# Low-rank dt, B and C of a Mamba layer in one product of 160 columns, with a new step table

## The diff under test

The low-rank part, B and C are made in one product per token block, with `xs` as stationary side and the 160 columns of `w_x` moving. ACT copies both parts out of the bank, PE turns the low-rank part with two transposes into the same bank, and ACT copies it again into `dt_lr`. The separate product for B and C and its semaphore are gone. The tables move too: one group goes from step 8 to step 21, so that steps 6 to 9 hold no group, and most of the other pieces move by one or more steps.

```diff
--- before.py
+++ after.py
@@ -369,27 +369,27 @@
     RING = 3
     NEG = -1e9
     QS = 30
-    PER_STEP = (0, 1, 2, 0, 1, 1, 0, 0, 1, 0, 1, 0, 1, 2, 2, 1, 1, 1, 1, 1, 0, 1, 1, 2, 1, 1, 2, 1, 2, 2, 1, 1)
-    OUT_AT = (0, 0, 3, 3, 4, 7, 7, 7)
-    SILU_AT = 4
+    PER_STEP = (0, 1, 2, 0, 1, 1, 0, 0, 0, 0, 1, 0, 1, 2, 2, 1, 1, 1, 1, 1, 0, 2, 1, 2, 1, 1, 2, 1, 2, 2, 1, 1)
+    OUT_AT = (0, 0, 3, 3, 4, 7, 8, 8)
+    SILU_AT = 5
     FX_AT = 6
     DT_AT = (9, 11)
-    ONE_AT = 13
-    CORR_AT = 18
-    Z_AT = (10, 10, 12, 12, 14, 15, 17, 17)
-    RES_AT = 6
+    ONE_AT = 14
+    CORR_AT = 16
+    Z_AT = (10, 10, 11, 12, 14, 16, 18, 18)
+    RES_AT = 5
     XNORM_AT = 12
-    XN_AT = (12, 14)
-    XHI_AT = (14, 16)
-    XLO_AT = (14, 18)
-    NORM_AT = 13
+    XN_AT = (13, 15)
+    XHI_AT = (14, 18)
+    XLO_AT = (15, 18)
+    NORM_AT = 14
     U_AT = (18, 18)
-    LG_AT = 20
+    LG_AT = 21
     ROUTE_AT = 24
     X_AT = (19, 21, 23, 27)
-    BC_AT = 21
-    CT_AT = 25
-    GATE_AT = 23
+    TURN_AT = 7
+    CT_AT = 23
+    GATE_AT = 27
     DTX_AT = (27, 28, 29, 29)
     SPLIT_EARLY = ((19, 21, 23, 25), (0, 2, 4, 8))
     ALONE = 6
@@ -441,6 +441,7 @@
         t2 = sb("la_t2", [P, DI, T])
         xs = sb("la_xs", [P, DI, T])
         dt_lr = sb("la_dt_lr", [P, T])
+        lowrank = dt_lr[:].rearrange("p (j r) -> p j r", j=TJ)
         bc_tok = sb("la_bc_tok", [P, 2, TJ, 2 * NS])
         c_t = sb("la_c_t", [NS, T])
         dt = sb("la_dt", [P, 2, DI, T])
@@ -507,8 +508,9 @@
         conv_step = sem("la_conv_step")
         xs_ready = sem("la_xs_ready")
         fx_filled = sem("la_fx_filled")
+        lowrank_copied = sem("la_lowrank_copied")
+        lowrank_turned = sem("la_lowrank_turned")
         dtlr_ready = sem("la_dtlr_ready")
-        bc_filled = sem("la_bc_filled")
         bc_ready = sem("la_bc_ready")
         ct_filled = sem("la_ct_filled")
         ct_ready = sem("la_ct_ready")
@@ -653,12 +655,11 @@
 
         BANK_FX = next_group(0, FX_AT)[1] % 2
         BANK_DT = tuple((next_group(0, DT_AT[k // 2])[1] + k) % 2 for k in range(4))
-        BANK_BC = next_group(0, BC_AT)[1] % 2
         BANK_CT = next_group(0, CT_AT)[1] % 2
-        AFTER_FX, AFTER_BC, AFTER_CT = (step_with_group(s) for s in (FX_AT, BC_AT, CT_AT))
+        AFTER_FX, AFTER_CT = (step_with_group(s) for s in (FX_AT, CT_AT))
         AFTER_DT = tuple(step_with_group(s) for s in DT_AT)
         THEN_DT = step_with_group(AFTER_DT[1])
-        assert sum(PER_STEP[DT_AT[0]:DT_AT[1] + 1]) == 1 and PER_STEP[AFTER_DT[1]] == 1 and not PER_STEP[FX_AT]
+        assert sum(PER_STEP[DT_AT[0]:DT_AT[1] + 1]) == 1 and PER_STEP[AFTER_DT[1]] == 1 and not sum(PER_STEP[FX_AT:TURN_AT + 1])
 
         split_steps = ([(-2, s) for s in SPLIT_EARLY[0]] + [(-1, s) for s in SPLIT_EARLY[1]]
                        + [(0, i * STEPS // SPLIT_MID) for i in range(SPLIT_MID)])
@@ -1124,15 +1125,16 @@
                     A.activation(res[:, j], res[:, j], ACT.Identity, scale=res_ln[:, 0, bass.ds(m * TJ + j, 1)],
                                  bias=res_ln[:, 1, bass.ds(m * TJ + j, 1)]).then_inc(res_scaled, 1)
 
-            def place_dt_lr(m):
+            def place_fx(m, slot):
                 act.wait_ge(fx_filled, m + 1)
                 after(act, lgt_filled, m - 2)
+                fx = ps_q[:, BANK_FX, 0:TJ * WX].rearrange("p (j n) -> p j n", j=TJ)
+                A.activation(lowrank, fx[:, :, 0:R], ACT.Copy).then_inc(lowrank_copied, 1)
+                A.activation(bc_tok[:, slot], fx[:, :, R:], ACT.Copy).then_inc(bc_ready, 1)
+
+            def place_dt_lr(m):
+                act.wait_ge(lowrank_turned, m + 1)
                 A.activation(dt_lr[:], ps_q[:, BANK_FX, 0:T], ACT.Copy).then_inc(dtlr_ready, 1)
-
-            def place_bc(m, slot):
-                act.wait_ge(bc_filled, m + 1)
-                A.activation(bc_tok[:, slot].rearrange("p j n -> p (j n)"), ps_q[:, BANK_BC, 0:TJ * 2 * NS], ACT.Copy)\
-                    .then_inc(bc_ready, 1)
 
             def place_c(m):
                 act.wait_ge(ct_filled, m + 1)
@@ -1228,9 +1230,9 @@
                     if s == SILU_AT and real(b + 1):
                         silu_x(b + 1)
                     if s == FX_AT + 1 and real(b + 1):
+                        place_fx(b + 1, 1 - slot)
+                    if s == TURN_AT + 1 and real(b + 1):
                         place_dt_lr(b + 1)
-                    if s == BC_AT + 1 and real(b + 1):
-                        place_bc(b + 1, 1 - slot)
                     if s == CT_AT + 1 and real(b + 1):
                         place_c(b + 1)
                     for k in range(4):
@@ -1668,13 +1670,22 @@
                 after(pe, ct_ready, m)
                 if real(mg):
                     after(pe, added, GROUPS * mg + ng - 1)
-                for i in range(DI):
-                    if first(m, 0):
-                        pe.wait_ge(xs_ready, i + 1)
-                    elif i == 0:
-                        pe.wait_ge(xs_ready, DI * (m + 1))
-                    last = M(ps_q[:, BANK_FX, 0:T], w_x[:, i, 0:R], xs[:, i], start=(i == 0), stop=(i == DI - 1))
+                for j in range(TJ):
+                    for i in range(DI):
+                        if first(m, 0) and j == 0:
+                            pe.wait_ge(xs_ready, i + 1)
+                        elif i == 0 and j == 0:
+                            pe.wait_ge(xs_ready, DI * (m + 1))
+                        last = M(ps_q[:, BANK_FX, j * WX:(j + 1) * WX], xs[:, i, j * P:(j + 1) * P], w_x[:, i],
+                                 start=(i == 0), stop=(i == DI - 1))
                 last.then_inc(fx_filled, 1)
+
+            def turn_lowrank(m):
+                pe.wait_ge(lowrank_copied, m + 1)
+                pe.wait_ge(bc_ready, m + 1)
+                for j in range(TJ):
+                    last = turn(ps_q[:, BANK_FX, j * P:(j + 1) * P], lowrank[:, j], ident[:])
+                last.then_inc(lowrank_turned, 1)
 
             def fill_dt(m, k, mg, ng):
                 pe.wait_ge(dtlr_ready, m + 1)
@@ -1686,16 +1697,6 @@
                     c = 2 * k + i
                     last = M(ps_q[:, BANK_DT[k], i * T:(i + 1) * T], w_dt[:, c * P:(c + 1) * P], dt_lr[:], start=True, stop=True)
                 last.then_inc(dt_filled, 1)
-
-            def fill_bc(m, mg, ng):
-                pe.wait_ge(soft_arg, 16 * (m + 1))
-                if real(mg):
-                    after(pe, added, GROUPS * mg + ng - 1)
-                for j in range(TJ):
-                    for i in range(DI):
-                        last = M(ps_q[:, BANK_BC, j * 2 * NS:(j + 1) * 2 * NS], xs[:, i, j * P:(j + 1) * P], w_x[:, i, R:],
-                                 start=(i == 0), stop=(i == DI - 1))
-                last.then_inc(bc_filled, 1)
 
             def turn_c(m, slot, mg, ng):
                 pe.wait_ge(bc_ready, m + 1)
@@ -1781,8 +1782,6 @@
                         pe.wait_ge(soft_arg, 16 * (b + 1) + 12)
                     if s == THEN_DT and real(b + 1):
                         pe.wait_ge(soft_arg, 16 * (b + 2))
-                    if s == AFTER_BC and real(b + 1):
-                        pe.wait_ge(bc_ready, b + 2)
                     if s == AFTER_CT and real(b + 1):
                         pe.wait_ge(ct_ready, b + 2)
                     for m, g in groups_at(b, s):
@@ -1792,8 +1791,8 @@
                             project_out(b - 1, i)
                     if s == FX_AT and real(b + 1):
                         fill_dt_lr(b + 1, *next_group(b, s))
-                    if s == BC_AT and real(b + 1):
-                        fill_bc(b + 1, *next_group(b, s))
+                    if s == TURN_AT and real(b + 1):
+                        turn_lowrank(b + 1)
                     if s == CT_AT and real(b + 1):
                         turn_c(b + 1, 1 - slot, *next_group(b, s))
                     for k in range(4):
```

## What the kernel has to compute

```python
xs = silu(conv)                       # 256 x 1024
dBC = xs @ W_x.T                      # 256 x 160
dt_lr = dBC[..., :128]
Bm = dBC[..., 128:144]
Cm = dBC[..., 144:]
dt = softplus(dt_lr @ W_dt.T + b_dt)  # 256 x 1024
dA = exp(dt[..., None] * A)
dBx = dt[..., None] * Bm[:, :, None, :] * xs[..., None]
h = dA_t * h + dBx_t                  # scan over the tokens
y_t = einsum('bdn,bn->bd', h, C_t)
```

## The kernel as it stood

| | before |
|---|---|
| median of 3 runs | 3336.85 us (3334.26 to 3343.86) |
| the profiled execution | 3339.85 us, span 3338.1 us |
| PE busy | 3014.3 us, 90% |
| DVE busy | 2815.2 us, 84% |
| ACT busy | 2359.9 us, 71% |
| POOL busy | 1960.4 us, 59% |
| PE in the slices of the layer stage | 9 tenths or more in nearly all |
| products for the low-rank dt (L1676), per image | 16 records, 128x256 |
| products for B and C (L1696), per image | 32 records, 128x32 |

### One profiled run, no edit

How to read it: one execution, slowest core, us unless ns; L and a number is a source line. 1 busy time by engine, 2 the same in 40 slices (tenths; PEclk the granted TensorE clock), 3 DMA queues, 4 the chain that set the end, 5 groups by cost and what they waited for, 6 DMA issues and landing times. The chain is left out here.

```text
span 3338.1 us, 56441 instructions
## 1 busy us (share of the span) xinstructions
PE 3014.3 (90%) x17449; PEld 2658.7 (80%) x17449; DVE 2815.2 (84%) x3266; ACT 2359.9 (71%) x4689; POOL 1960.4 (59%) x1204
## 2 busy tenths in 40 slices
PE   2556677999999999999999999999999989699998
PEld 2455556889898989898988989898988879677776
DVE  8937889998999999999999998999999963377776
ACT  5748998978788888979797878888887730133333
POOL 0035988677676767676767677676767640033333
PEclk9777888999999999999999999999999999899999
DMA  1264544666666666666666676666666565511111
GB/s 41 64 230 136 168 158 164 224 239 220 231 221 245 224 214 246 228 244 223 229 229 230 212 251 209 237 228 233 238 221 243 211 242 189 219 46 58 52 52 58
DMA packets 231615, 634.75 MB, mean 190 GB/s; under 512 B 18464, under 2 KB 109856, under 8 KB 230688
## 3 DMA queue, kind: packets, MB, share of 16 engines
q1 hardware_dynamic: 231328, 631.25, 53.9%
HBM read 574.30 MB, written 56.89 MB: 189 GB/s over the span
## 5 line engine op out<-in xcount | busy, mean ns | idle before, releaser
L922 POOL TENSOR_TENSOR la_y<-la_y,la_z 128x1024 f32<-128x1024 f32 x512 | 1229.2, 2404 | 664.0 <-DVE la_z L1348 656.3
L1338 DVE TENSOR_TENSOR_SCAN la_ps_d<-la_da,la_ps_d 128x1024 f32<-128x1024 f32 x512 | 1170.1, 2285 | 86.9 <-PE la_ps_d L1571 46.3
L1081 ACT ACTIVATE la_da<-la_dt,la_a 128x255 f32<-128x255 f32 x2048 | 870.5, 504 | 0.6
L1069 ACT ACTIVATE la_dts<-la_dtx_t,la_bc_tok 128x512 f32<-128x512 f32 x1024 | 683.3, 720 | 51.3 <-PE la_ps_d L1571 43.0
L1348 DVE TENSOR_TENSOR la_z<-la_ps_d,la_c_all 128x1024 f32<-128x1024 f32 x512 | 622.9, 1217 | 22.9 <-POOL la_y L922 5.2
L1571 PE MATMUL la_ps_d<-la_ident,la_dts 128*128 128x128 f32 x4096 | 550.8, 279 | 87.2 <-ACT la_dts L1069 39.2
L1571 PEld LDWEIGHTS la_ps_d<-la_ident,la_dts 128*128 128x128 f32 x4096 | 484.5, 144 | 154.7 <-issue 93.4
L1595 PE MATMUL la_ps_p<-la_u_t,la_ring 128*128 128x256 f32 x2032 | 495.4, 393 | 17.0 <-DVE la_t L1377 9.2
L1586 PE MATMUL la_ps_q<-la_e_hi,la_x_hi 128*128 128x384 f32 x2048 | 482.9, 357 | 21.9 <-DMA la_e_lo<-wlo_scratch 13.9
L1595 PEld LDWEIGHTS la_ps_p<-la_u_t,la_ring 128*128 128x128 f32 x2032 | 391.0, 198 | 66.8 <-issue 17.9
L1586 PE MATMUL la_ps_q<-la_e_lo,la_x_hi 128*128 128x384 f32 x2048 | 443.3, 337 | 0.0
(11 more groups left out here) (266 smaller groups left out, 3465.4 us busy)
## 6 DMA issues: line engine op xcount, KB each, us to landing
la_e_hi<-whi_scratch SPq DMA_DIRECT2D x246, 768.0 KB, 4.3
la_e_lo<-wlo_scratch SPq DMA_DIRECT2D x246, 768.0 KB, 6.0
la_ring<-in_w_in SPq DMA_DIRECT2D x127, 512.0 KB, 4.3
la_c_all<-c_scratch SPq DMA_DIRECT2D x128, 256.0 KB, 5.1
la_ring<-in_w_out SPq DMA_DIRECT2D x64, 512.0 KB, 5.7
whi_scratch<-la_e_hi SPq DMA_DIRECT2D x32, 384.0 KB, 2.3
wlo_scratch<-la_e_lo SPq DMA_DIRECT2D x32, 384.0 KB, 3.4
ff_h<-h_scratch SPq DMA_DIRECT2D x17, 512.0 KB, 3.7
```

What stands on the lines that cost most here:

```text
L922: G.tensor_tensor(y[:, ch], y[:, ch], z[:, s % 2], ALU.add).then_inc(y_added, 1)
L1069: A.activation(dts[:, t % 2, j], dtx_t[:, j, half * HP:(half + 1) * HP], ACT.Copy, scale=bc_tok[:, slot, j, n:n + 1]).then_inc(dts_ready, 1)
L1081: A.activation(da[:, t % DA_SLOTS, i, 1:T], dt[:, slot, c, 1:T], ACT.Exp, scale=a_w[:, c, n:n + 1])\
L1338: V.tensor_tensor_scan(ps_d[:, s % 2], da[:, s % DA_SLOTS].rearrange("p i t -> p (i t)"), ps_d[:, s % 2], 0.0, ALU.mult, ALU.add).then_inc ...
```

## Expected

PE was taken to bound each image: 3.1 us of work saved plus 2.6 us of clock loss regained made 5.7 us per image, 92 us over 16 images. Three quarters, 70 us, gave 3267 us, between 3230 and 3310 us.

## On the chip

The edit saved 0.76% of the run time.

The kernel after takes 3311.8 us (median of 4 runs, 3310.5 to 3314.8) against 3337.6 us: ratio 0.9924, interval 0.9909 to 0.9939, so 0.8% or about 25 us faster. The profiled execution has a span of 3309.5 us, 28.6 us less than before.

The account below looks back on a forecast made before the run.

Parts of the forecast that it names:

- PE is the bound, and its time counts: Over one image PE is busy 156.77 of 157.40 us; time taken from PE shortens it, DVE leaving at most 12 us.
- The work saved is 3.1 us per image: Low-rank and B and C products, 7.92 us, become one of 4.5 us plus turns of 0.26, saving 3.1 us per image.
- A clock drop behind the short product costs another 2.6 us in every image: Behind the B and C product, slowed x product and drive lose 2.6 us per image; without short products clock stays up.
- A quarter of the sum is lost to waits in steps 6 to 9, which hold no group of expert products: In steps 7 and 9 PE waits for DVE, perhaps ACT's copies before the turns, so three quarters kept, 70 us.
- All sixteen images gain alike: Over the whole kernel: 5.7 us per image, 92 us over 16 images, if all of it lands.
- The kernel could have become slower by two waits of 2 us around ACT's copies, with a clock drop behind them: Chain to dt product in bare steps: 4 us lost against 3.1 saved per image, about 3351 us; slower chance 0.06.

## Review

### Why the prediction was wrong

The forecast was 3267 us, 70 us faster; the kernel became about 26 us faster, 3311.8 against 3337.6 us. The main cause of the measured gain is PE's own work: 6.94 us for the two products of an image before, 4.56 us for product and turns after, 2.38 us less, in a stage that PE bounds. The twelve images in the middle of the profile got 26.0 us shorter together, against 12 times 2.38 = 28.6 us; an image with neither a clock drop nor a pause of PE went from 153.4 to 151.4 us. Of the missing 44 us some 31, three quarters of 42, are a gain from the clock, forecast for every image, that did not come.

- **PE is the bound, and its time counts.** Right. DVE's and ACT's busy times did not move. With three quarters of the B and C product left out of the kernel before, 2.7 us of PE's work, an image without a clock drop took 150.85 instead of 153.45 us, 2.6 us less, and the kernel 3294.5 against 3339.7 us.
- **The work saved is 3.1 us per image.** The direction was right, the size too large: 2.4 us. The new product was sized well (4.5 forecast, 4.34 measured, and 0.26 against 0.22 for the turns). The old B and C product was not: its 4.30 us came from an image in which the clock fell while it ran; in an image without a drop it costs PE 3.48 us. And lengths of timeline rows overlap, so distances between starts should have been used. The spacing of its records is 3.48 / 32 = 109 ns, for only 32 columns; that of the new product's is 4.34 / 32 = 136 ns for 160 columns, and the drive's, with 128 columns, 0.88 / 8 = 110 ns. So 32 columns cost as much as 128 here. By the Trainium skill, "TensorE: Matmul & The Clock Gate", section "LDWEIGHTS (loading the stationary operand)", a weight load takes a time that goes with its columns, by its formula an estimate of 107 ns for 128. The spacing in this trace agrees with it, though a single load shows 192 ns in the profile, overlapping the next. That the loads set the spacing of the 32-column records is likely by these numbers, but no run tested it.
- **A clock drop behind the short product costs another 2.6 us in every image.** This is the step that failed, and it carried 42 of the 92 us of the sum. Such a drop exists, but its frequency was taken from one image. In the profile before, the clock was low for 13.7 us in all over the twelve images, in three of them, always behind the B and C product; and the image read for the forecast had the longest of the three, 6.8 us of low clock against 3.4 in each of the others. After the change no drop stands there, but five others do, 17.1 us in all, so nothing was won. The granted clock of the whole span says the same: 0.958 on average in the 22 later runs of the kernel before, 0.959 in the four of the kernel after. The timeline of the kernel after at one of the five, and its windows:

```profile
1497.72 0.86 PE L1588 MATMUL la_ps_q<-la_e_hi,la_x_lo 128*128 128x384 f32 x4
1500.93 1.22 PE L1573 MATMUL la_ps_d<-la_ident,la_dts 128*128 128x128 f32 x8 [2.35 <-issue]
1501.94 5.18 PE L1662 MATMUL la_ps_p<-la_ring,la_yg 128*128 128x512 f32 x8
```

```profile
1498.00:1501.00 3.00, 0.65 (x5) 0.36 (x4) 0.01 (x1) 1.66 (x5) 3.00 (x2) 1.00 0.58 169
1502.00:1505.00 3.00, 3.00 (x5) 1.29 (x5) 3.00 (x3) 3.00 (x7) 2.34 (x2) 0.50 0.98 289
```

  PE stands still for 2.35 us, waiting for nothing that the profile shows, at the end of the loop body that holds two images; the clock is at its lower level behind it. This pause stands five times in the twelve images of every kernel. In the kernel after all five bring a drop; in the kernel before none did. In the other four kernels three or four of the five do, also where only the B and C product was cut to a quarter (three). Why it brings a drop there and not in the kernel before was not tested, and each count is from one execution.
- **A quarter of the sum is lost to waits in steps 6 to 9, which hold no group of expert products.** No such loss: PE's waits over the twelve images are 21.3 us before and 19.8 us after. The new waits that the product brings without the tables lie in steps 12 and 21. With the product alone, on the old tables, PE waited 6.2 us for ACT and 5.0 us for DVE there in twelve images, and the kernel took 3326.2 us. The new tables leave 2.0 us of the first and none of the second. With one group of expert products put back from step 21 to step 8, the input projection in step 21 waited 17.5 us for DVE, and the kernel took 3331.2 us. So about half of the gain comes from the tables (the product alone gained 13.5 us, both together 25.8), but only beside the new product: the tables alone made the kernel slower, 3350.3 against 3339.7 us.
- **All sixteen images gain alike.** Not so. The first three were 8.3 us slower in the profile after, and the stretch from the last image to the end 10.9 us faster. For both the cause is open. In the first images PE stands idle for much of the time (from 300 to 550 us of the kernel before it is busy for 33 to 37 of every 50 us), so a saving of PE's work need not shorten them, and the longer chain product, copy, turn, copy may cost there; that was argued, not shown, and with the product alone this stretch was only 2.9 us slower. The end was 6.6 to 10.1 us shorter in the other four kernels too, the tables alone among them, so it cannot be put down to the new product.
- **The kernel could have become slower by two waits of 2 us around ACT's copies, with a clock drop behind them.** This did not come: in the image read, both copies were done at 1532.87 us, 1.9 us before PE reached the turns at 1534.76 us.

### What to carry to other kernels

An event seen in one period of a loop is a term of the sum only after the same stretch of three or four other periods has been read; the granted clock of the kernel before, read by windows over the whole stage, is 1.00 throughout in nine of the twelve images. Size a piece by the distance between starts, in an undisturbed period. And when a piece of work is taken out of a full engine, ask what stood behind it: here a 3.5 us product had been hiding a wait for a bank, and something else had to be moved into the gap before the gain came.

### What the runs showed of the hardware

The granted clock can fall while TensorE has no pause at all: behind 32 fp32 records of 32 moving columns, each with its own 128x128 weight load and 109 ns apart, it fell from the upper level (2.4 GHz) to the lower (1.2 GHz) in 3 of 12 images, and in the kernel with the new tables alone in 5 of 12. In the three kernels without this product, and in that with a quarter of it, no drop stood there in 48 images. The clock also fell behind a pause of 2.2 to 3.0 us between busy stretches, but not each time: in 19 of the 25 pauses of the other five kernels, in none of the five of the kernel before. The Trainium skill, "TensorE: Matmul & The Clock Gate", section "What's actually happening", has the clock fall after idleness and calls the monitor's window free-running. That the same code drops in some images only would fit a free-running window, which no run here tested. But behind the short product the clock fell with no idle time of PE in the 25 us before, in all eight cases, and there the measurement decides.
